# Expert layers of a four-layer kernel: lists of 64 places, first weights prepared in the router's stage

**Profile.** How to read it: one execution, slowest core, us unless ns; L and a number is a source line. 1 busy time by engine, 2 the same in 40 slices (tenths; PEclk the granted TensorE clock), 3 DMA queues, 4 the chain that set the end, 5 groups by cost and what they waited for, 6 DMA issues and landing times. The chain is left out here.

```text
span 3447.6 us, 111726 instructions
## 1 busy us (share of the span) xinstructions
PE 3097.1 (90%) x44818; PEld 1899.2 (55%) x44820; DVE 2603.3 (76%) x5536; ACT 2138.3 (62%) x3231; POOL 1074.1 (31%) x1362
## 2 busy tenths in 40 slices
PE   4795899999999999999999999999994796888969
PEld 1574555555655555655555565555551575644536
DVE  7784878888688788777888868878866784466665
ACT  2231678878588788767887858878862232275533
POOL 1532433333333333343333333333321533300014
PEclk7797999999999999999999999999996798999989
DMA  4433000000000000000000000000003433000001
GB/s 156 122 61 63 1 3 3 2 2 4 15 3 2 2 3 2 3 15 3 3 2 2 4 3 3 2 2 3 2 4 108 116 67 89 1 1 1 0 1 49
DMA packets 74542, 79.55 MB, mean 23 GB/s; under 512 B 14608, under 2 KB 69312, under 8 KB 74304
## 3 DMA queue, kind: packets, MB, share of 16 engines
q1 hardware_dynamic: 53696, 57.42, 5.2%
q0 software_dynamic: 12288, 17.05, 3.1%
q10 hardware_dynamic: 8384, 2.67, 0.4%
HBM read 51.68 MB, written 29.62 MB: 24 GB/s over the span
## 5 line engine op out<-in xcount | busy, mean ns | idle before, releaser
L1068 PE MATMUL at_logits<-at_k_hi,at_q_hi 128*128 128x512 f16 x2048 | 780.9, 381 | 28.7 <-issue 15.6
L939 ACT ACTIVATE at_p_full<-at_logits,at_nmax,at_iscale 128x1024 f32<-128x1024 f32 x512 | 617.1, 1205 | 303.4 <-DVE at_nmax L672 296.9
L1068 PE MATMUL at_logits<-at_k_lo,at_q_hi 128*128 128x512 f16 x2048 | 776.5, 379 | 0.0
L1068 PE MATMUL at_logits<-at_k_hi,at_q_lo 128*128 128x512 f16 x2048 | 776.3, 379 | 0.0
L879 POOL TENSOR_TENSOR at_q_lo<-at_q_full,at_q_hi 128x256 f16<-128x256 f32 x512 | 344.6, 673 | 1161.1 <-DVE at_q_hi L661 1156.7
L685 DVE SCALAR_TENSOR_TENSOR at_p_lo<-at_p_full,at_rsum,at_p_hi 128x1024 f16<-128x1024 f32 x512 | 657.0, 1283 | 9.5 <-ACT at_p_hi L945 6.6
L945 ACT ACTIVATE at_p_hi<-at_p_full,at_rsum 128x1024 f16<-128x1024 f32 x512 | 597.0, 1166 | 11.8 <-DVE at_rsum L680 11.8
L949 ACT COPY at_a<-at_mixed 128x512 f32 (+1 forms) x1024 | 544.2, 586 | 14.0 <-PE at_mixed L1084 14.0
L667 DVE TENSOR_REDUCE at_top<-at_logits 128x1 f32<-128x512 f32 x512 | 353.2, 690 | 212.0 <-PE at_logits L1068 175.8
L1080 PEld LDWEIGHTS at_mixed<-at_wp_hi,at_p_hi 64*128 64x128 f16 x8192 | 358.3, 95 | 236.3 <-ACT at_a L949 185.8
L1080 PE MATMUL at_mixed<-at_wp_hi,at_p_hi 64*128 64x64 f16 x8192 | 418.5, 191 | 15.5 <-ACT at_a L949 12.3
(11 more groups left out here) (299 smaller groups left out, 4615.4 us busy)
## 6 DMA issues: line engine op xcount, KB each, us to landing
moe_x_wdown<-in_W_down SPq DMA_DIRECT2D x16, 640.0 KB
rows_scratch<-moe_r_rows SPq DMA_DIRECT2D x2, 4224.0 KB, 14.5
moe_x_wup<-in_W_up SPq DMA_DIRECT2D x8, 682.0 KB, 5.2
moe_r_x<-in_x SPq DMA_DIRECT2D x8, 512.0 KB, 10.7
at_x<-x_scratch SPq DMA_DIRECT2D x4, 1024.0 KB, 5.4
x_scratch<-at_x SPq DMA_DIRECT2D x32, 128.0 KB, 1.7
moe_r_x<-x_scratch SPq DMA_DIRECT2D x8, 512.0 KB, 11.4
last_x_residual<-x_scratch SPq DMA_DIRECT2D x8, 512.0 KB, 9.8
```

Source lines behind the costliest of these rows:

```text
L939: nc.scalar.activation(p_full[:, slot % 2, :], psL[:, slot % 2, :], ACT.Exp, bias=nmax[:, slot:slot + 1], scale=iscale[:, 0:1], accum_out= ...
L1068: last = nc.tensor.matmul(psL[:, slot % 2, keys], left[:, slot, c, :], right[:, c, keys], start=k == 0, stop=k == 5)
```

**Old kernel.**

| | before |
|---|---|
| median of three runs | 3447.37 us |
| the profiled execution, its own time / its span | 3449.43 / 3447.6 us |
| busy: PE, DVE, ACT, POOL (share of the span) | 90%, 76%, 62%, 31% |
| first `route` ends, first list comparison starts | 92.66 us |
| first `experts`, last result scaled for the scatter | 283.6 us |
| 97.46 to 112.55 us: PE busy, granted clock | 8.28 of 15.09 us, 0.50 |
| 112.55 to 131.30 us: PE busy, granted clock | 16.55 of 18.75 us, 0.77 |
| 131.30 to 150 us: PE busy, granted clock | 18.68 of 18.70 us, 0.83 |
| 150 to 180 us: PE busy, granted clock | 24.21 of 30 us, 0.89 |
| 180 to 275 us: PE busy, granted clock | 94.00 of 95 us, 1.00 |
| DVE, one low part of a down matrix / of the up matrix | 1.82 / 1.57 us |
| DVE, one maximum over a down matrix / over the up matrix | 1.74 / 1.56 us |

**Task.**

```python
def expert_layer(x, Wr, br, W_up, b_up, W_down, b_down):   # x: 4096 x 256, layer-normalised
    S = softmax(x @ Wr + br)                     # 4096 x 8
    G, idx = top_k(S.T, 512)                     # per expert: its 512 tokens
    tokens = x[idx]
    # two experts share one up matrix (4 groups), FFN = 682
    mid = silu(einsum('keh,ehf->kef', tokens, W_up[group]) + b_up[group])
    out = einsum('kef,efh->keh', mid, W_down) + b_down
    return zeros_like(x).at[idx].add(G * out)

x = x + 0.5 * expert_layer(layernorm(x), ...)
x = x + talking_heads_attention(layernorm(x), ...)
x = x + 0.5 * expert_layer(layernorm(x), ...)
x = x + 0.5 * channel_mix(layernorm(x), ...)
x = x + linear_attention(layernorm(x), ...)
x = x + 0.5 * channel_mix(layernorm(x), ...)
```

**Patch.** Lists are made of 8 blocks of 64 places instead of 4 of 128: a comparison handles 2048 instead of 4096 elements, and each token tile takes two matmuls of 64 columns, one into each half of the output's partitions, in place of one of 128. The weights of the first two experts are loaded in `route`, behind the tokens and ahead of a copy of the input; their maxima are taken there by DVE before the probabilities, ScalarE makes the high parts after the probabilities, and GpSimd the low parts. `experts` starts with five lists, then the first expert (with the second's transposes inside it), a sixth list, the second expert; the seventh and eighth lists, their gathers and comparisons move into the loop. The transposed rows get two buffers, the bias row's constant is set by GpSimd, and gathers 7 and 8 are issued after scatters 1 and 2. Further weights are handled as before, without group 0. The diff, cut to its core:

```diff
+            full = (FB - 1) * P
+            biases = b_down.rearrange("(e d) -> e d", d=DIM)
+            sp.dma_start(g.wup[:, :, :], w_up[0].rearrange("(c p) f -> p c f", p=P)).then_inc(up_in, 16)
+            sp.wait_ge(pad_ready, 2)
...
+            nc.vector.memset(g.wdown[:, :, FB - 1, :], 0.0).then_inc(pad_ready, 1)
+            nc.vector.memset(g.bup[:, FB - 1, :], 0.0).then_inc(pad_ready, 1)
+            nc.vector.memset(g.ones[:, :], 1.0)
+            nc.vector.memset(g.least[:, :, 0:1], 1 / A_MAX)
+            nc.vector.memset(g.least[:, :, 1:2], 1e-30)
...
+            first = g.maxima[:, 0, 0:1]
+            dve.wait_ge(up_in, 16)
+            nc.vector.tensor_reduce(first, g.wup[:, :, :].rearrange("p c f -> p (c f)"), AX_X, ALU.max,
+                                    apply_absolute_value=True).then_inc(maxima_part, 1)
+            dve.wait_ge(bias_in, 32)
+            nc.vector.tensor_reduce(g.bias_max[:, :], g.bup[:, :, 0], AX_X, ALU.max, apply_absolute_value=True).then_inc(maxima_part, 1)
+            dve.wait_ge(maxima_part, 2)
+            nc.vector.scalar_tensor_tensor(first, first, KC * DIM ** 0.5, g.bias_max[:, :], ALU.mult, ALU.add).then_inc(maxima_part, 1)
+            dve.wait_ge(down_in, 48 * PER_GROUP)
+            for m in range(PER_GROUP):
+                nc.vector.tensor_reduce(g.maxima[:, m, 1:2], g.wdown[:, m].rearrange("p f d -> p (f d)"), AX_X, ALU.max,
+                                        apply_absolute_value=True).then_inc(bounded, 1)
+            dve.wait_ge(maxima_part, 3)
+            for m in range(1, PER_GROUP):
+                nc.vector.tensor_copy(g.maxima[:, m, 0:1], first).then_inc(bounded, 1)
...
-            link(nc.vector.tensor_scalar(hi[:, :, :], pos[:, :, :], float(P), None, ALU.is_ge))
-            for k in range(2, EC):
-                link(nc.vector.scalar_tensor_tensor(hi[:, :, :], pos[:, :, :], float(k * P), hi[:, :, :], ALU.is_ge, ALU.add))
-            link(nc.vector.scalar_tensor_tensor(g.place[:, :, :], hi[:, :, :], -float(P), pos[:, :, :], ALU.mult, ALU.add))
-            link(nc.vector.tensor_tensor(block_of[:, :, :], hi[:, :, :].rearrange("p e t -> p (e t)").unsqueeze(2).broadcast_to([P, ET, EC]),
-                                         iota_row[:, 0:EC].unsqueeze(1).broadcast_to([P, ET, EC]), ALU.is_equal))
-            flat_values = g.values[:, :, :, :, :].rearrange("p v e t k -> p v (e t) k")
+
+            link(nc.vector.tensor_scalar(shifted_pos[:, :, :], pos[:, :, :], (1 - PLACES) / 2, PLACES * 1.5 * 2.0 ** 23, ALU.add, ALU.add))
+            link(nc.vector.tensor_scalar(hi[:, :, :], shifted_pos[:, :, :], -PLACES * 1.5 * 2.0 ** 23, 1 / PLACES, ALU.add, ALU.mult))
+            link(nc.vector.scalar_tensor_tensor(g.place[:, :, :], hi[:, :, :], -float(PLACES), pos[:, :, :], ALU.mult, ALU.add))
+            dve.wait_ge(numbers_ready, 1)
+            link(nc.vector.tensor_tensor(block_of[:, :, :], hi[:, :, :].rearrange("p e t -> p (e t)").unsqueeze(1).broadcast_to([P, BLOCKS, ET]),
+                                         blocks[:, :, :], ALU.is_equal))
+            flat_values = g.values[:, :, :, :, :].rearrange("p v k e t -> p v k (e t)")
             nc.vector.tensor_scalar(flat_values[:, 0], block_of[:, :, :], tokp[:, 0:1], None, ALU.mult)
-            dve.wait_ge(numbers_ready, 1)
-            nc.vector.tensor_tensor(flat_values[:, 1], block_of[:, :, :], tokt4[:, :, :], ALU.mult)
+            nc.vector.tensor_tensor(flat_values[:, 1], block_of[:, :, :], tokt_all[:, :, :], ALU.mult)
...
+            pool.wait_ge(up_high, 1)
+            nc.gpsimd.tensor_tensor(g.wup_lo[:, :, :], g.wup[:, :, :], g.wup_hi[:, :, :].bitcast(F32), ALU.subtract)
+            for m in range(PER_GROUP):
+                pool.wait_ge(down_scaled, m + 1)
+                pool.wait_ge(down_high, m + 1)
+                nc.gpsimd.tensor_tensor(g.wd_lo[:, m], wd_scaled[:, m], g.wd_hi[:, m], ALU.subtract)
...
+            act.wait_ge(up_in, 16)
+            nc.scalar.copy(g.wup_hi[:, :, :], g.wup[:, :, :]).then_inc(up_high, 1)
+            act.wait_ge(scaled, 1)
+            act.wait_ge(down_in, 48 * PER_GROUP)
+            for m in range(PER_GROUP):
+                nc.scalar.activation(wd_scaled[:, m], g.wdown[:, m], ACT.Copy, scale=g.scale[:, m, 1:2]).then_inc(down_scaled, 1)
+                nc.scalar.activation(g.wd_hi[:, m], g.wdown[:, m], ACT.Copy, scale=g.scale[:, m, 1:2]).then_inc(down_high, 1)
             act.wait_ge(const_in, 16 * 8)
-            nc.scalar.copy(tokt4[:, :, :], tokt[:, :, :].rearrange("p e t -> p (e t)").unsqueeze(2).broadcast_to([P, ET, EC]))
-            nc.scalar.copy(g.numbers[:, :, :], iota_row[:, :].unsqueeze(2).broadcast_to([P, P, TILES])).then_inc(numbers_ready, 1)
+            nc.scalar.copy(blocks[:, :, :], iota_row[:, 0:BLOCKS].unsqueeze(2).broadcast_to([P, BLOCKS, ET]))
+            nc.scalar.copy(tokt_all[:, :, :], tokt[:, :, :].rearrange("p e t -> p (e t)").unsqueeze(1).broadcast_to([P, BLOCKS, ET]))
+            nc.scalar.copy(g.numbers[:, :, :], iota_row[:, 0:PLACES].unsqueeze(2).broadcast_to([P, PLACES, TILES])).then_inc(numbers_ready, 1)
...
-        FIRST_LISTS = 4
-
-        bound_room = lambda e: psD[:, 0, 0, 0:2] if e < 2 else psI[:, 0, 0:2]
+        FIRST_LISTS = 5
+        LATE_LIST = 6
...
+            nc.gpsimd.memset(hidden[32:64, FB - 1, :], 1.0).then_inc(ones_ready, 1)
+            for e in range(LATE_LIST):
+                gather(e)
+            for e in range(EXPERTS):
+                scatter(e)
+                if LATE_LIST + e < EXPERTS:
+                    gather(LATE_LIST + e)
...
-                nc.vector.tensor_tensor(onehot[:, e % 2], g.place[:, e, :].unsqueeze(1).broadcast_to([P, P, TILES]),
+                nc.vector.tensor_tensor(onehot[:, e % 2], g.place[:, e, :].unsqueeze(1).broadcast_to([P, PLACES, TILES]),
                                         g.numbers[:, :, :], ALU.is_equal).then_inc(onehot_ready, 1)
...
             for e in range(FIRST_LISTS):
                 compare(e)
                 if e == 0:
                     make_index(0)
-                    nc.vector.memset(hidden[32:64, FB - 1, :], 1.0).then_inc(ones_ready, 1)
-                    nc.vector.memset(ones[:, :], 1.0).then_inc(ones_ready, 1)
-                    nc.vector.memset(least[:, 0:1], 1 / A_MAX).then_inc(ones_ready, 1)
-                    nc.vector.memset(least[:, 1:2], 1e-30).then_inc(ones_ready, 1)
                 elif e >= 2:
                     make_index(e - 1)
             make_index(FIRST_LISTS - 1)
-            low_up(0)
             low_rows(0)
-            bound(0)
-            bound(1)
-            compare(4)
             compare(5)
-            dve.wait_ge(ones_ready, 4)
-            scales(0)
-            make_index(4)
+            split(0, range(0, 3))
+            low_rows(1)
+            split(0, range(3, FB))
             make_index(5)
-            low_rows(1)
-            scales(1)
-            split(0, range(FB))
-            compare(6)
-            compare(7)
-            low_down(0)
-            make_index(6)
-            make_index(7)
             for e in range(EXPERTS):
                 if e + 1 < EXPERTS:
                     if e:
                         scales(e + 1)
-                    low_down(e + 1)
+                        low_down(e + 1)
                     split(e + 1, range(FB))
+                if 0 <= e - 1 < EXPERTS - LATE_LIST:
+                    make_index(LATE_LIST + e - 1)
                 if e + 2 < EXPERTS:
-                    if e % PER_GROUP == 0:
-                        low_up(e // PER_GROUP + 1)
                     low_rows(e + 2)
                 weigh(e, 0)
                 weigh(e, 1)
                 if e + 2 < EXPERTS:
+                    if e % PER_GROUP == 0:
+                        low_up(e // PER_GROUP + 1)
                     bound(e + 2)
                 weigh(e, 2)
                 weigh(e, 3)
+                if LATE_LIST + e < EXPERTS:
+                    compare(LATE_LIST + e)
...
-            high_up(0)
-            act.wait_ge(const_in, 32)
             act.wait_ge(ones_ready, 1)
             high_rows(0)
-            gate(0)
-            high_down(0)
+            gate(0, range(0, 3))
             high_rows(1)
-            high_down(1)
+            gate(0, range(3, FB))
...
+                if e == LATE_LIST:
+                    pe.wait_ge(scaled, 1)
                 for t in range(TILES):
-                    last = nc.tensor.matmul(psI[:, e % 2, 0:2 * EC].rearrange("p (v k) -> p v k", v=2), onehot[:, e % 2, :, t],
-                                            g.values[:, :, e, t, :], start=t == 0, stop=t == TILES - 1)
+                    for h in range(P // PLACES):
+                        half = slice(h * PLACES, (h + 1) * PLACES)
+                        last = nc.tensor.matmul(psI[half, e % 2, 0:2 * EC].rearrange("p (v k) -> p v k", v=2), onehot[:, e % 2, :, t],
```

(158 more changed lines are left out.)

18 lines of the change are left out of this document (7 added, 11 removed).

**After the run.** New time over old: 1.0070, so slower.

| | before | after |
|---|---|---|
| median of four runs | 3447.97 us | 3472.07 us |
| the profiled execution / its span | 3449.43 / 3447.6 us | 3477.31 / 3475.5 us |
| first expert layer: first comparison starts | 92.66 us | 101.98 us |
| first comparison to first transposes, layer 1 / 2 | 15.42 / 15.59 us | 20.87 / 20.73 us |
| first to third transposes, layer 1 / 2 | 37.04 / 37.09 us | 31.02 / 30.34 us |

The kernel became slower: ratio 1.0070, 95% interval 1.0058 to 1.0081, some 24 us. Of the rows, "first to third transposes" is the only stretch that got shorter, and part of that is a move: four lists stood in it before (8.2 us), one stands in it now (3.69 us).

The account below looks back on a forecast made before the run. The prediction took each expert layer's serial start chain, then TensorE's work in the loop, as the bound. Terms 4.5 + 2 + 4 + 4 + 2 - 1 = 15.5 us per layer, 31 for two, taken as 29, gave 3418 us (3402 to 3437).

Parts of the forecast that it names:

- the price of a list: Lists ahead of the gathers: two 64-column matmuls per tile cost no more than one of 128, 2.08 us per list.
- this chain: Serial start of each expert layer, comparison to first up product: first transposes come about 4.5 us sooner.
- the fifth list: Start of each expert layer: this list moves into the wait for the gather, worth 2 us.
- The low parts: Weight splitting: DVE loses two of these operations, 1.82 us each; the sum held no cost for them on GpSimd.
- The halved comparison: Start of each expert layer: a comparison of half the size takes about 1.1 instead of 2.28 us.
- the gather's faster issues: Start of each expert layer: gather issue took 2.26 us beside full comparisons; the gather should end about 2 us earlier.
- the early maxima in VectorE's idle time: Before the probabilities: 1.56 + 2 x 1.74 us fit into 9.90 us idle if weights have landed; about 1 us lost.
- the vanished wait before the second up product: Second expert's transposes move into the first up product, removing this gap: 2.2 us and about as much for the transposes.
- that of 5.8 us for the first results: Wait before the first down product: most of it should go, as DVE loses low parts and waits less for lists.
- The strongest way to a slower kernel: Lists cost twice the time and late weights delay probabilities 6 us or more: near 3460 us; chance of slower 0.06.
- Its first half: In the rival for a slower kernel: 64 matmuls cost twice the time, 2.1 us more for each of eight lists.
- the loop's time: Expert loop, 180 to 275 us: TensorE's own work bounds it, PE busy 94.00 of 95 us, and that work stays.

**Why the prediction was wrong.**

The forecast was 3418 us, 29 us faster; the kernel took 3472.07 us, 24 us slower.

**Main cause: the lists.** The step that failed is the price of a list: the prediction let two matmuls of 64 columns cost no more than one of 128, on the evidence of 84 matmuls in 32-column tiles of the attention, 29.5 ns apart. In the changed kernel the 64-column matmuls follow each other every 56 to 60 ns at a granted clock of 0.50 and every 57.7 ns at 1.00, so that a list takes 3.6 to 3.8 us instead of 2.1. With lists of 128 places put back alone, the ratio to the kernel before went from 1.0070 to 1.0001: 24 us for two layers, of which 1.3 us a layer are VectorE's spreading of positions over 8 blocks instead of 4. Eight lists of 1.6 us more are 12.8 us in each layer, 25.6 us in both. Part of that fell into idle time; against it stands the granted clock, which averages 0.74 in the 11 us behind the sixth list and 0.85 behind the first late list of the loop, and stays at 1.00 there with lists of 2.1 us. Behind the sixth list this alone is worth 2.8 us: the up product that follows takes 11.1 us, against 8.4 with lists of 128 places. So the first transposes came 5.5 us later after the first comparison, not 4.5 us sooner.

**The gather was not the pacer.** The forecast took 4.5 us off this chain as if the gather went on pacing it, and let the fifth list, 2 us, hide in the wait for the gather. In the changed kernel four lists ran without a break and the transposes followed the fifth without waiting for the gather. An estimate from its rows shows that the gain would have been too large at the forecast price too: the first list starts 1.3 us after the start of the first comparison and the second 1.6 us after the first list has ended, so that five lists of 2.08 us would end 13.3 us after that start, only 2.1 us sooner than the transposes before (15.42 us).

**Why 64 columns were slow.** The columns of one matmul lay 64 bytes apart. Laid side by side, with nothing changed but the order of axes in the comparison and its table, the same matmuls took 29 ns at the low clock and 19 ns at the high one, and the kernel 3450.82 us beside 3449.56 us for the one before (one execution each), although its comparisons took 2.28 us again. The evidence taken from the attention had packed columns: its stationary operand is `v[:, j, pair, s * HD:s * HD + PAIR]`, 32 numbers side by side. The prediction left the layout out. The Trainium skill, page "Advanced Engine Details and Errata", section Memory Cachelines, says that reads which touch a new 16-byte line of SBUF with each access pay a penalty. The run with packed columns agrees, 57.7 against 19 to 29 ns. With the same step of 64 bytes 128 columns took 65 ns and 32 columns in four tiles 16.7 ns, 0.51 and 0.52 ns a column against 0.90 for 64. Whether these two would be faster packed no run shows, and why two tiles of 64 columns cost more a column than either stays open.

**Second cause, missing from the sum: GpSimd.** The low parts were taken for free on GpSimd. Each of its operations held one of VectorE's counting operations until it had ended, 2.6 to 2.9 instead of 0.48 us, three times per layer, on a chain of dependent rounds that nothing overlaps: 6.5 and 6.7 us in the two layers. With only the low parts moved, to VectorE in the next stage, no round was held and the ratio fell to 1.0036, 12 us. The Trainium skill, page "SBUF — State Buffer", section "Who interferes with whom", says that a VectorE instruction with two inputs in SBUF contends with a GpSimd instruction that reads SBUF, that the port pair they share is an exclusive lock, and that the order of issue decides which of them blocks. The trace agrees: of the operations in a round only the one with two tensors in SBUF was held, to within 0.3 us of GpSimd's end.

**What held, and where its gain went.** The halved comparison (1.23 us), the gather's faster issues (about 1 us each instead of 2), the early maxima in VectorE's idle time, the vanished wait before the second up product and that of 5.8 us for the first results came as forecast. (Those 5.8 us stood inside the first down product, ahead of its third block, which needed a result buffer that VectorE had not yet emptied, and not before the product, where the forecast put them.) From the first to the third transposes a layer gained 6 to 7 us, but 4.5 us of that is list work that had left the stretch. And with both causes undone, which gives up the halved comparisons too, the kernel was only 0.28% faster than before (3442.42 against 3451.55 us), 9 us. Its first layer shows where the rest went. From the first to the third transposes it took 26.87 us instead of 37.04, 6.0 us of that by lists that had moved out; but the first transposes came 17.0 instead of 15.42 us after the first comparison, and from the third transposes to the last result it took 142.60 instead of 138.51 us. There the two late lists take 2.1 us each where TensorE has no idle time to hide them, and new waits, 4.8 us for activations and 3.6 us for maxima, took the place of those that went. The forecast had taken the loop's time for unchanged.

**The rival named.** The strongest way to a slower kernel was put as lists of twice the time together with weights that hold the probabilities back by 6 us or more, near 3460 us; a slower kernel had a chance of 0.06. Its first half is what happened, at 1.8 times; of the second there were 3.0 us in one layer of the profiled execution. The loss through GpSimd stood in no rival.

**What to carry to other kernels.**

Before a matmul is cut into column tiles, look at how its stationary columns lie in memory and take the price from a row with the same layout and width: here the order of a table's two axes was worth some 20 us (one execution each). Work moved to GpSimd is not off the path because GpSimd is idle; check what VectorE runs at that moment, above all operations with two inputs from SBUF on a serial chain: three operations on GpSimd cost 6.5 us a layer here. When the pacer of a stretch is relieved, ask which engine paces it next.

**What the runs showed of the hardware.**

- A 64-column bf16 load with a step of 64 bytes and its 8-column matmul follow each other every 56 to 60 ns at a granted clock of 0.50 and every 57.7 ns at 1.00; packed, every 29 and 19 ns.
- With the same step, 32 columns in four tiles take 16.7 ns each, 128 columns 65 ns.
- A strided list took the same at both levels of the granted clock: 3.56 to 3.82 us at 0.50 and 3.69 us at 1.00 with 64 columns, 2.04 and 2.14 us with 128, 2.17 and 2.14 us with 32. Only the packed list followed the clock, 1.87 and 1.21 us.
- Behind strided lists of 3.69 us the granted clock fell, to a mean of 0.74 and 0.85 over 11.3 us, though TensorE was never idle in them; behind lists of 1.21 us (64 packed matmuls) and 2.14 us (32 of 128 columns, 128 of 32) it stayed at 1.00. Two lists of 128 columns in a row, as in the kernel before (4.1 us), had the same effect: 0.53 over the next 3.0 us, with TensorE busy throughout (145.2 to 148.2 us).
- Between two GpSimd operations that follow each other VectorE's held operation gets through: by the records the first ended at 52.14 us, the held one at 52.41 us, and GpSimd's next had started at 52.08 us (the profiler's times on GpSimd are rough).
